# An attention and expert-choice block on one core: a two-group threshold search and a new end stage

## What was changed

The eight experts are searched in two groups of four, so that a group's probabilities fill 128 columns in place of 256. The first group keeps 15 rounds of 2 bits, first on the upper 16 bits as float32 whole numbers, then on the lower 16. Two of the three counts of a round stay on VectorE, the third is the sum of a Sign on ScalarE; a round is closed by two operations in a row after the sums, with a third ahead of them. The second group (experts 4 to 7) is searched in 10 rounds of 3 bits with 7 candidates, in between the work of the list of expert 1 and of the experts 0 and 1; its places are found during expert 2. The loops over experts are written out, and the lists have their own index tiles. The iota table for the one-hot products is made by GpSimd at the start, no longer by ScalarE after the softmax.

In the end stage the loads of `ysum` no longer wait for the rows of expert 6 to be gathered; the down products of expert 6 use four banks of PSUM; three blocks' moments stand ahead of the sums of expert 6; part of the norm factors moves from GpSimd to VectorE; the rows of expert 7 are gathered behind the factors of expert 6's rows, and are normed on VectorE in place of ScalarE.

The diff, cut to its core:

```diff
+            for h in range(2):
+                sp.wait_ge(s_prob, h + 1)
+                with nc.allow_non_contiguous_dma(reason="four probabilities a token"):
+                    sp.dma_start(table_t[:, :, D + EH * h:D + EH * (h + 1)], prob[:, h]).then_inc(s_probout, 16)
...
             sp.wait_ge(s_ybfree, LATE + 2)
-            sp.wait_ge(s_gat[1], 16 * KT * G)
-            sp.wait_ge(s_ylate, 16 * KT)
             for b in range(NB):
                 tiles = slice(b * TB, (b + 1) * TB)
                 sp.dma_start(h_all[:, tiles, 0:D], ysum_t[:, tiles, :]).then_inc(s_yin[b], 16)
...
+                pe.wait_ge(s_prob, h + 1)
+                pe.transpose(ps[:, 7 * h, 0:P], prob[:, h].rearrange("p s e -> p (s e)"), ident).then_inc(s_svmm, 1)
+            for r in range(ROUNDS):
+                pe.wait_ge(s_cnt, r + 1)
+                pe.wait_ge(s_sign, r + 1)
+                pe.matmul(ps[:, 1, 0:CAND], same[:], cnt[:], start=True, stop=True).then_inc(s_tot, 1)
...
+                    if e < 2 and f in (3, FT - 1):
+                        count_second(2 + 4 * e + f // 4)
+                    if e == 2 and f == 1:
+                        totals_of(1)
+                    if e == 2 and f == 3:
+                        places_of(1)
+                if e + 2 < E and e != 2:
...
                                        start=(f == 0), stop=(f == FT - 1))
                     mm.then_inc(s_dmm, 1)
+                    if e < 2 and j % 2:
+                        count_second(4 + 4 * e + j // 2)
+                    if e == 2 and j == 0:
+                        lists(4)
 
             lists(0)
+            for r in range(2):
+                count_second(r)
+            turn(0)
             lists(1)
...
-                                  ALU.bitwise_or).then_inc(s_cand, 1)
-                dve.wait_ge(s_cand, r + 2)
-                for q in range(CAND):
-                    last = dve.tensor_scalar(out_[:, q, :], values, cand[:, q:q + 1].bitcast(F32), 0.0, ALU.is_ge, ALU.add,
+            dve.tensor_copy(high, high_i).then_inc(s_high, 1)
+            dve.wait_ge(s_high, 2)
+
+            def count(r, values, at):
+                for q in range(CAND - 1):
+                    last = dve.tensor_scalar(junk[:, q, :], values, at[:, 1 + q:2 + q], 0.0, ALU.is_ge, ALU.add,
                                              accum_out=cnt[:, q:q + 1])
                 last.then_inc(s_cnt, 1)
+
+            def step_on(r, line, at):
+                now = S_ROUND + 2 * LANES * line
+                dve.scalar_tensor_tensor(out=ahead[:], in0=stp[:, S_SIGN:S_SIGN + LANES], scalar=at[:, 0:1],
+                                         in1=stp[:, now + 3 * LANES:now + 4 * LANES], op0=ALU.mult, op1=ALU.add).then_inc(s_ahead, 1)
                 dve.wait_ge(s_tot, r + 1)
-                dve.scalar_tensor_tensor(out=thr[:, 1:1 + CAND], in0=ps[:, 1, 0:CAND], scalar=KSEL - 0.5,
-                                         in1=cand[:].bitcast(F32), op0=ALU.is_ge, op1=ALU.mult).then_inc(s_kept, 1)
-                dve.wait_ge(s_kept, r + 1)
-                dve.tensor_reduce(thr[:, 0:1], thr[:], AX.X, ALU.max).then_inc(s_thr, 1)
-
-
+                dve.scalar_tensor_tensor(out=kept[:], in0=ps[:, 1, 0:CAND], scalar=1.0, in1=stp[:, S_LIMIT:S_LIMIT + CAND],
+                                         op0=ALU.mult, op1=ALU.is_ge, accum_out=level[:]).then_inc(s_level, 1)
+                dve.wait_ge(s_ahead, r + 1)
+                dve.wait_ge(s_level, r + 1)
+                dve.scalar_tensor_tensor(out=cand[:], in0=stp[:, now:now + LANES], scalar=level[:, 0:1], in1=ahead[:],
...
+                dve.wait_ge(s_cand, r + 1)
+
+            def start_of(line):
+                now = S_ROUND + 2 * LANES * line + LANES
+                return stp[:, now:now + LANES]
 
             for r in range(HIGH):
-                search(r, sv_high[:], junk_high)
-            with dve.Fori(0, (ROUNDS - HIGH) // 4) as turn:
-                for k in range(4):
-                    search(4 * turn + (k + HIGH), sv[:], junk)
-            dve.wait_ge(s_thr, ROUNDS + 1)
-
-
-
-            dve.tensor_scalar(above[:], sv[:], thr[:, 0:1], 0.0, ALU.is_gt, ALU.add, accum_out=totals[:, 0:1]).then_inc(s_pick, 1)
-            dve.tensor_scalar(equal[:], sv[:], thr[:, 0:1], 0.0, ALU.is_equal, ALU.add, accum_out=totals[:, 1:2]).then_inc(s_sel, 1)
-            dve.wait_ge(s_pick, 1)
-            dve.tensor_tensor_scan(nabove[:], above[:], above[:], 0.0, ALU.add, ALU.max).then_inc(s_pick, 1)
-            dve.wait_ge(s_sel, 1)
...
-            dve.tensor_tensor(place[:], place[:], chosen[:], ALU.mult).then_inc(s_pick, 1)
-
-            dve.wait_ge(s_pickmm, 1)
-            dve.tensor_scalar(slot_i[:], ps[:, 0, 0:CH], -1.0, None, ALU.add).then_inc(s_slot, 1)
...
+            def guess(r):
+
+                dve.wait_ge(s_thr2, r + 1)
+                at = S_STEP2 + r * CAND2
+                dve.tensor_tensor(cand2[:], thr2[:, 0:1].bitcast(I32).to_broadcast([P, CAND2]), stp[:, at:at + CAND2].bitcast(I32),
+                                  ALU.bitwise_or).then_inc(s_cand2, 1)
+                dve.wait_ge(s_cand2, r + 1)
+                for q in range(CAND2):
+                    last = dve.tensor_scalar(junk2[:, q, :], sv2[:], cand2[:, q:q + 1].bitcast(F32), 0.0, ALU.is_ge, ALU.add,
+                                             accum_out=cnt2[:, q:q + 1])
+                last.then_inc(s_cnt2, 1)
+
+            def settle(r):
+
+                dve.wait_ge(s_tot2, r + 1)
+                dve.scalar_tensor_tensor(out=thr2[:, 1:1 + CAND2], in0=ps[:, 7, 0:CAND2], scalar=KSEL - 0.5,
+                                         in1=cand2[:].bitcast(F32), op0=ALU.is_ge, op1=ALU.mult).then_inc(s_kept2, 1)
+                dve.wait_ge(s_kept2, r + 1)
+                dve.tensor_reduce(thr2[:, 0:1], thr2[:], AX.X, ALU.max).then_inc(s_thr2, 1)
 
             def spread(e):
...
-                gates(g, e + 1, 1 - k)
+                    dve.wait_ge(s_gat[e % 2], 16 * KT * (e // 2 + e % 2))
+                dve.tensor_copy(gate[:, e, :].unsqueeze(2), xg[:, e % 2, :, D + e:D + e + 1]).then_inc(s_gate, 1)
+
+            def expert(e):
+                if e == 2:
+                    dve.wait_ge(s_thr2, ROUNDS2 + 1)
+                    choose(1, sv2[:], thr2[:, 0:1])
+                    gates(e + 1)
+                    spread(e + 2)
+                else:
+                    spread(e + 2)
+                    if e < 2:
+                        for r in range(2 + 4 * e, 4 + 4 * e):
+                            guess(r)
+                            settle(r)
+                    numbers(e + 2)
+                    gates(e + 1)
 
                 dve.wait_ge(s_ybfree, e + 2)
                 for j in range(KT):
...
                     dve.wait_ge(s_dmm, KT * e + (j + 1))
-                    dve.tensor_scalar(yb[:, j, :], ps[:, 4 + j % 2, 0:D], gate[:, k, j:j + 1], None, ALU.mult).then_inc(s_y, 1)
+                    dve.tensor_scalar(yb[:, j, :], ps[:, 4 + j % 2, 0:D], gate[:, e, j:j + 1], None, ALU.mult).then_inc(s_y, 1)
+                    if e == 2 and j == 0:
+                        numbers(e + 2)
+                    if e < 2 and j % 2:
+                        settle(4 + 4 * e + j // 2)
 
             dve.sem_inc(s_y, 2)
             dve.wait_ge(s_iotas, 1)
...
+            numbers(0)
+            dve.wait_ge(s_svmm, 2)
+            dve.tensor_copy(sv2[:], ps[:, 7, 0:P]).then_inc(s_sv2, 1)
+            dve.wait_ge(s_sv2, 1)
+            for r in range(2):
+                guess(r)
+                settle(r)
             spread(1)
...
+                dve.tensor_scalar(fve[:, at], fmv[:, at, 1], EPS, None, ALU.add).then_inc(s_fve, count)
+                dve.tensor_scalar(fneg[:, at], fmv[:, at, 0], -1.0, None, ALU.mult).then_inc(s_fneg, count)
 
             def block_moments(b):
...
+            def centred(tile, out_, in_, done):
+
+                dve.wait_ge(s_frs, tile + 1)
+                dve.tensor_scalar(out_, in_, fmv[:, tile, 0:1], frs[:, tile:tile + 1], ALU.subtract, ALU.mult).then_inc(done, 1)
...
+            for b in range(3):
+                block_moments(b)
             dve.wait_ge(s_add, 16 * KT * LATE)
             dve.wait_ge(s_ylate, 16 * KT)
-            late_sum(LATE, 0, yb)
-            for j in range(1, KT):
+            for j in range(KT):
                 late_sum(LATE, j, yb)
-                block_moments(j - 1)
-            block_moments(KT - 1)
-
-            for b in range(KT, NB):
+                if j % 2 == 0:
+                    block_moments(3 + j // 2)
+            for b in range(5, NB):
                 block_moments(b)
             dve.wait_ge(s_y, KT * (LATE + 1) + 2)
             moments(NT, lambda t: yb[:, t, :], KT)
-
-            for tile in range(NT - 2 * TB, NT):
-                dve.wait_ge(s_frs, tile + 1)
-                dve.tensor_scalar(h_all[:, tile, 0:D], h_all[:, tile, 0:D], fmv[:, tile, 0:1], frs[:, tile:tile + 1],
```

(121 more changed lines are left out.)

367 lines of the change are left out of this document (197 added, 170 removed).

## The computation

```python
x = _layernorm(x + _L0_attn_ref(x, ...))           # attention, its own norm and residual inside
logits = xf @ Wr + br                               # [4096, 8]
Sm = softmax(logits, axis=-1)
G_t, idx_t = top_k(Sm.T, k)                         # k = 4096 / 8 = 512 tokens for each expert
tokens = xf[idx]
mid = silu(einsum('keh,ehf->kef', tokens, W_up[group]) + b_up[group])   # F = 682, groups of 2 experts
out = einsum('kef,efh->keh', mid, W_down) + b_down
y = zeros_like(xf).at[idx].add(G[..., None] * out)
x = _layernorm(x + y)
```

## Where the time went without the edit

| what | before |
|---|---|
| median time | 472.81 us |
| time of the profiled execution | 475.33 us |
| its span | 473.5 us |
| TensorE busy | 368.0 us (78%) |
| VectorE busy | 214.3 us (45%) |
| ScalarE busy | 146.7 us (31%) |
| GpSimd busy | 178.6 us (38%) |
| stretch 188 to 206 us (search): VectorE, TensorE busy | 14.48, 1.49 us |
| stretch 262 to 410 us (experts): VectorE, TensorE, GpSimd busy | 29.19, 148.00, 69.73 us |
| stretch 440 to 474 us (end): VectorE, TensorE, GpSimd busy | 6.10, 12.04, 18.14 us |

### Its profile

One profiled execution on the slowest core, in us unless ns is written; L12 is line 12 of the kernel. 1 busy time (PEld: TensorE's weight loads), 2 busy tenths in 40 slices (PEclk: granted clock), 3 DMA queues, 4 the chain that ended last, 5 costly groups with the idle time before them and its releaser, 6 DMA issues.

```text
span 473.5 us, 5759 instructions
## 1 busy us (share of the span) xinstructions
PE 368.0 (78%) x1619; PEld 243.3 (51%) x1619; DVE 214.3 (45%) x681; ACT 146.7 (31%) x325; POOL 178.6 (38%) x280
## 2 busy tenths in 40 slices
PE   5899998879988840001369999999999999987830
PEld 3788875547776620000325647474756566552520
DVE  2555645667988767778630121213130301058220
ACT  1443323336766756000013030212112120318320
POOL 0000070003577882000360273735445362626753
PEclk9999998999999895555559999999999999998885
DMA  8834546100234334000030163423524262489531
GB/s 281 267 118 153 177 134 208 43 0 2 91 111 158 132 135 101 0 0 0 6 87 1 46 107 102 92 57 81 127 70 67 72 125 82 66 253 350 175 148 44
DMA packets 45512, 50.56 MB, mean 107 GB/s; under 512 B 8153, under 2 KB 38450, under 8 KB 45490
## 3 DMA queue, kind: packets, MB, share of 16 engines
q1 hardware_dynamic: 39538, 40.21, 26.0%
q0 software_dynamic: 5952, 10.10, 11.0%
HBM read 32.86 MB, written 17.43 MB: 106 GB/s over the span
## 4 chain that ended last, share of the span: by engine, by line
PE 59%; DVE 14%; POOL 10%; issue 6%; DMA 6%; ACT 2%; SPq 1%; POOLq 0%; DVEq 0%; ACTq 0%
PE ps L755 15%; PE ps L734 14%; PE ps L586 6%; PE ps L594 6%; PE ps L570 5%; DVE junk L959 4%; PE ps L708 3%; PE ps L670 3%; PE ps L657 3%; POOL rstd L1248 2%; DMA h_all<-ysum 2%; DMA out<-h_all 1%; POOL out L1352 1%; PE ps L721 1%; SPq L533 1%
## 5 line engine op out<-in xcount | busy, mean ns | idle before, releaser
L755 PE MATMUL ps<-wdn_s,ht_all 128*128 128x256 f32 (+1 forms) x384 | 97.1, 400 | 3.5 <-ACT ht_all L1190 2.0
L734 PE MATMUL ps<-xgt,wup_s 128*128 128x512 f32 (+1 forms) x192 | 90.1, 623 | 3.8 <-ACT ht_all L1190 2.5
L755 PEld LDWEIGHTS ps<-wdn_s,ht_all 128*128 128x128 f32 (+1 forms) x384 | 68.9, 192 | 30.0 <-issue 18.7
L1190 ACT ACTIVATE ht_all<-ps,bup_s 128x512 f32<-128x512 f32 (+1 forms) x48 | 32.9, 686 | 119.5 <-PE ps L734 119.3
L1292 POOL DMA_INDIRECT xg<-table,idx x32 | 34.1, 1066 | 92.0 <-DVE idx L1034 67.1
L1300 POOL DMA_INDIRECT ysum<-yb,idx_add x24 | 48.1, 2005 | 52.5 <-DVE idx_add L1050 39.1
L734 PEld LDWEIGHTS ps<-xgt,wup_s 128*128 128x128 f32 (+1 forms) x192 | 34.3, 186 | 55.1 <-issue 47.6
L1059 DVE TENSOR_SCALAR yb<-ps,gate 128x256 f32<-128x256 f32 x24 | 11.6, 484 | 62.8 <-PE ps L755 62.8
L570 PE MATMUL ps<-wqkv_s,heads 128*128 128x264 f32 x128 | 33.4, 409 | 7.1 <-DMA heads<-xt 5.2
L670 PE MATMUL ps<-wp_s,turned 128*128 128x264 f32 x128 | 35.1, 398 | 0.0
L570 PEld LDWEIGHTS ps<-wqkv_s,heads 128*128 128x128 f32 x128 | 25.8, 203 | 12.0 <-issue 7.4
(11 more groups left out here) (166 smaller groups left out, 508.9 us busy)
## 6 DMA issues: line engine op xcount, KB each, us to landing
wdn_s<-wdn SPq DMA_DIRECT2D x8, 640.0 KB
heads<-xt SPq DMA_DIRECT2D x8, 512.0 KB, 3.7
h_all<-x SPq DMA_DIRECT2D x8, 512.0 KB, 5.5
ht_all<-xtq SPq DMA_DIRECT2D x8, 512.0 KB, 3.6
table<-x SPq DMA_DIRECT2D x32, 128.0 KB, 1.7
ysum<-x SPq DMA_DIRECT2D x32, 128.0 KB, 1.8
h_all<-ysum SPq DMA_DIRECT2D x8, 512.0 KB, 8.1
out<-h_all SPq DMA_DIRECT2D x8, 512.0 KB, 6.1
```

The source lines that it names most:

```text
L734: mm = pe.matmul(ps[0:width, f % 2, :], wup_s[:, c, f * P:f * P + width], xgt[:, c, :], start=(c == 0), stop=(c == C - 1))
L755: mm = pe.matmul(ps[:, bank, 0:D], mid[0:rows_, f, j * P:(j + 1) * P], wdn_s[0:rows_, f, :], start=(f == 0), stop=(f == FT - 1))
L1190: act.activation(mid[0:width, f, :], ps[0:width, f % 2, :], ACT.Silu, bias=bup_s[0:width, bass.ds(g, 1), f:f + 1].rearrange("p a f -> p (a ...
```

## A guess before measuring

The prediction took the search's successive rounds, mostly VectorE's three counts, and the end stage's late loads of the sums as bounds. Its terms, 12 - 2.5 + 7.5 = 17 us saved, gave 455.8 us, range 449 to 463.

## On the chip

New time over old: 0.9585, so faster.

The changed kernel takes 453.15 us (median of four runs, 451.31 to 455.42) against 472.97 us of the kernel before: ratio 0.9585, 95% interval 0.9538 to 0.9631, about 19.8 us less. Its profiled execution has a span of 453.6 us where that of before had 473.5.

The account below looks back on a forecast made before the run.

Parts of the forecast that it names:

- Search: First group's fifteen rounds: from 2.16 to about 1.4 us each, plus half-wide places and a single transpose; net 12 us saved.
- a step between upper and lower bits: In the first group's search, between rounds on the upper and lower 16 bits: costs 1 us.
- Second group: Ten rounds under TensorE's products; ten short products with waits and expert 1's list stay on the path: 2.5 us lost.
- End stage: Loads of the sums start some 7.5 us earlier, sharing DMA with the gather; stores finish near 446.5 us: 7.5 us saved.
- The tail: Two rounds of indirect stores behind the end stage's stores: keeps its length but for about 0.5 us.
- strongest way to the other side: TensorE's queue waits two to three us per second-group round, DMA volume alone sets the end: about 476 us; slower 0.03.

## Review

### Why the prediction was right, and where it was wrong

The time was forecast at 455.8 us (449 to 463) and came out at 453.15. The main cause of the outcome is that two waits became shorter: the rounds of the first group's search, and the end stage. With three counts of 256 columns on VectorE put back into the changed kernel the search took 10.1 us more, and the kernel's ratio to the one before rose from 0.9585 to 0.9805 (10.4 us). The kernel before with three parts of the new end stage took 7.1 us less than without (ratio 0.9849).

The forecast's sum was 12 us for the search, less 2.5 for the second group, plus 7.5 for the end: 17. In the two profiled executions it was 12.8 for the search, less 1.6 from the list of expert 0 to expert 3, plus 9.4 for the end, less 1.5 ahead of the search and plus 0.7 in the experts 3 to 5: 19.8. That the total came so near is in part luck, as terms too small and a loss that wasn't in the sum stood against each other.

- **Search, forecast 12 us: right, 12.8.** The forecast took a round from 2.16 to about 1.4 us because half the width shortens each count and the Sign (ScalarE's operation that makes the third count) runs beside two of them. A round took 1.44 us. The forecast used 2.16 us for all fifteen rounds of before, though those on the lower bits took 2.27. From the first count to the last round's product the search became 10.9 us shorter (forecast: 11.4, less 1 for a step between upper and lower bits), and from there to the first list 1.9 us (forecast 1.5 to 2). With the third count back on VectorE a round took 1.71 us and the search 4.0 us more; with 256 columns as well it took 2.10 us and the search 6.1 us more again. A count of 256 columns follows the last after 0.40 us, one of 128 after 0.27, so 0.13 us are saved and 0.14 stay that don't depend on the width. That halving the columns doesn't halve a count is what the Trainium skill, page "VectorE: DVE Perf Modes", section "The TRN2 errata", describes as a fixed cost per instruction; the two durations agree.
- **Second group, forecast 2.5 us lost: over-sized.** The loss was put down to ten short products with their waits and to the list of expert 1 behind the transposes. From the list of expert 0 to the start of expert 3 the trace shows 1.6 us more than before (94.5 against 92.9). But it has a fall of TensorE's clock in expert 2 worth 1.7 us, which four other runs with the same order of products didn't have: there the stretch took 91.6 to 92.0 us. Two runs with the old search and the old order took 91.6 and 92.0 us too; the profiled execution of the kernel before, at 92.9, had needed 13.3 us for expert 0's up products where they needed 12.1 and 12.5. With TensorE's clock alike the second group thus costs nothing that these traces can tell; no run took it out alone. The first two of its ten rounds do lie in the chain ahead of expert 0's first up product, but they and the list of expert 1 take the place of the wait for the gather: from the list of expert 0 to that product it is 13.5 us, before 14.1. The other eight, with products of 0.2 us, lie under the experts' products, and no wait of TensorE for them stands in the chain.
- **End stage, forecast 7.5 us, measured 9.4: the size was near, the reason was the step that failed.** The forecast was that the loads of the sums start some 7.5 us earlier and that the stores therefore finish 7 us earlier, with only a little given back to the gather that shares DMA with them. The stores did finish 7.9 us sooner behind the last addition (36.5 us, before 44.3). But early loads alone, put into the kernel before, made it 0.45% slower. They meet the gather of expert 6's rows, which landed 5.4 to 6.0 us behind its last issue where it had taken 2.7. In the old kernel VectorE's first sum stands behind that gather, and TensorE too, as its down products had only two banks of PSUM and waited for a sum to free one. The early loads pay with two other parts: the moments (means and variances) of three blocks ahead of VectorE's wait for that gather, and four banks, so that TensorE runs on. The changed kernel lost 6.2 us by its timed ratio with the loads waiting again, 5.2 us with VectorE's sums ahead of the moments, and 3.5 us with two banks. From the first addition of expert 5's results to the write of expert 6's sums the kernel before with all three parts has 27.46 us, the changed kernel 27.61, the kernel before 33.66. So the forecast's term came near its number while most of what makes it pay wasn't in it.
- **The tail, forecast at 0.5 us shorter: under-sized.** From the last store's landing to the end it is 18.5 us, before 20.0, and both hold in the other traces (18.4 to 18.5 in four more with the new end stage untouched, 20.0 and 20.1 in two more with the old factors). GpSimd's last factors (what the norms multiply by) were four operations from 458.65 to 460.75 us with ScalarE's norm behind. Now the first pair's is one of 0.75 us with VectorE's norm behind. That this shorter work is the reason is read from the trace and was not run alone. From the write of expert 6's sums to the end the changed kernel has 36.79 us where it had 40.13, but in the four other traces 37.0 to 39.2, so of these 3.3 us only the 1.5 are steady.
- **Not seen: the iota table.** This is the table for the one-hot products that make the lists. GpSimd's copy for it at the start met a VectorE operation and made it 3.90 us long in place of 0.68. A group of products that began at 25.79 us before began at 27.57 now, and only 0.25 us of that was there ahead of the copy. The forecast doesn't speak of it. The 1.5 us do reach the search: among executions with TensorE's clock alike in the stage ahead, the first count came at 184.76 us where VectorE had been held and at 183.33 where it hadn't. In two of seven executions with the copy there VectorE began first and wasn't held.
- **The forecast's strongest way to the other side**, waits for the second group's counts and an end that DMA volume alone sets, didn't come: TensorE has no such wait in the chain, and loads and stores moved earlier. Its price of 476 us didn't follow from its own terms, either: 20 to 30 us for ten rounds and no gain at the end give 481 to 491 us.

### What to carry to other kernels

Starting a transfer earlier is only worth what the engines in its way can do with it. Ask which small gather it will now crowd, and whether an engine's next instruction waits for that gather; then put work that doesn't need it in front, and give the producer enough buffers to run on. In a chain of short rounds, count what one engine does between two hand-overs: moving one of three counts to an idle engine and halving the width were worth 4 and 6 us, and the same kind of work was free once it lay under another engine's products. A single profile with a short clock fall or a late stage isn't evidence for either: look for the same stretch in the other runs, and sort them by what differed ahead of it.

### What the runs showed of the hardware

GpSimd and VectorE held each other up, VectorE for a whole instruction. When GpSimd's 128x4096 copy had begun (19.64 us), a VectorE operation with two inputs in SBUF issued at 19.88 us took 3.90 us, to 0.55 us behind the copy's end. Where VectorE had begun first (19.24 us), the copy took 4.05 us in place of 3.59 and VectorE's operation 0.74. The Trainium skill, page "SBUF — State Buffer", section "SBUF: two separate sides", says that the port pair which the two share is an exclusive lock, and that whichever starts first gets it for the whole instruction; both orders in these traces agree.

The gather of 512 rows landed 2.7 us behind its last issue with DMA quiet and 5.4 to 6.0 us beside the loads of the sums.

TensorE's granted clock fell from 1.00 to 0.50 in three of seven executions of one instruction order and not in the others, at the same place (behind 32 narrow products between down products), for 1.7 us of time. Between 68 and 92 us, too, executions differed: with the clock at 1.00 throughout the search's first count came at 183.33 us, and with falls in both halves of that stretch at 186.5 to 187.1 (without VectorE being held in either).
